# First keys and first q of an attention and FFN kernel: fewer low halves, four pieces, a part of the mask first, more filler matmuls, and a new table of units

## The chip, the cores and the metric

The kernel runs as one program on all 8 cores of one Trainium2 chip. The metric is the device time of the slowest core in microseconds (us), the median of several runs. Each core takes 1024 of the 8192 rows and computes alone; all of them read the same weights.

## The reference, cut to what matters

```python
x = x + xattn(layernorm(x), ctx, ctx, mask, Wq, Wk, Wv, Wo)     # 16 heads of 32, 154 keys
x = x + ffn(layernorm(x), W1, b1, A1, B1, R1, W2, b2, A2, B2, R2)
# xattn: q,k,v = einsum(...); attn = q.k / sqrt(32); attn = where(mask == 0, -inf, attn)
#        p = softmax(attn); o = p.v; out = einsum('bsd,ed->bse', o, Wo)
# ffn:   _mole(relu(_mole(x, W1, ...)), W2, ...), _mole = x.W + b + routed LoRA of 3 experts, rank 8
```

All of it is fp32. x is (4, 2048, 512), the context (4, 154, 512).

## The kernel before, in words

Each fp32 product is made of three fp32r products: an operand is split in a high half (a copy in fp32r, made by ScalarE, "ACT") and a low half (operand minus high half, a subtraction by VectorE, "DVE", or GpSimd, "POOL"), and TensorE ("PE") adds high x high, high x low and low x high. So 12 matmuls of 128x512 make one q projection for one group of four heads (`Q`), 12 of 128x256 one key projection (`K`), 12 a value projection (`V`) or an output projection (`Y`), 15 the product of the probabilities with the values (`PV`). `M` makes the column means of Wq in plain fp32 (two records a matmul in the trace), with which DVE centres Wq (`centre`), so that the layer norm's mean needs no subtraction of its own. The variance is taken from the rows of x by DVE (`stats`: three small instructions), POOL raises it to the power -1/2 (`power`, line 1748), and the result scales the scores.

The attention runs over 32 units u (2 tiles of 512 rows x 4 head groups x 4 blocks of 128 rows). A unit has these parts:
- PE `score(u)` (line 564): two pairs of matmuls, 128x308, one pair for two heads. Each pair waits until DVE has read the same bank of unit u-1.
- DVE `read_scores(u)` (line 1449): four instructions that scale, add the mask's bias and take the maximum. Then `invert(u-1)`.
- ACT `exps(u)` (line 1095): four exponentials with their sums.
- POOL `normalise(u)` (lines 1817, 1819).
- PE `transpose_probs(u-3)` (lines 574, 577), three units later, and ACT and DVE make its high and low halves (`probs_hi`, `probs_lo`).

Beside the units, four tables written out by hand say what else each engine does at step u, always in that order: `PLAN` (the units of PE: M, K, Q, V, PV, Y, X; the engines take their results at step u+1), `PREPARE_HI` (ACT), `PREPARE_LO` (DVE), `POWERS` and `POOL` (POOL). Each engine's instructions run in order; a wait holds all that is behind it. `WARM` gives numbers of filler matmuls (`warm`, line 880: 128x128, fp32, two records each) before M0, before K0, after K0 and after Q0.

The start, up to the first score: SP issues the loads in one row (lines 482 to 494): Wq group 0, context, Wk group 0, four parts of x transposed, rows of x, mask, then Wk, Wq and rows of x of the groups 1 to 3, Wv and the rest. PE: fillers, M0, fillers, K0, Q0, `score(0)`. ACT: high halves, last of them the keys of group 0 (eight copies, 32x154) and q (two copies, 64x512). DVE: low halves, then the keys of group 0 (eight subtractions, line 1294), stats of the first 128 rows, the low halves of q (two subtractions, 64x512), the bias from the mask of all four blocks (line 1378), `read_scores(0)`. POOL: `power` of the first rows, then the low halves of Wk groups 1 and 2 (line 1756), then the units. `K1` waits for the low half of Wk group 1.

The keys of a group lie in two places for each head, one for each half of the partitions; q lies in them as high half in one half of the partitions and low half in the other, and which half is which goes by the pair of heads.

At the end of the first projections SP waits for the fourth Q of tile 0 (line 506) and loads the second tile of x transposed (line 507).

Of the kernel before, what the change touches and what calls it, by code (L numbers as in the profile page):

```python
# [21 lines left out]
P = 128  # L22
# [15 lines left out]
SUB = TILE // P  # L38
# [6 lines left out]
Q = 32  # L45
# [18 lines left out]
def raw(ap):  # L64
# [20 lines left out]
    13: [("Q", 1, 0, 0)],  # L85
    14: [("Q", 1, 0, 1)],
    15: [("Q", 1, 1, 0), ("PV", 0, 2, 0)],
# [7 lines left out]
    24: [("Q", 1, 3, 0), ("Q", 1, 3, 1)],  # L95
# [14 lines left out]
    0: [("wq", 1), ("wk", 3)],  # L110
    1: [("wq", 2), ("wv", 0), ("wv", 1), ("wv", 2)],
    3: [("wv", 3), ("wq", 3), ("lora", 0)],
# [4 lines left out]
    10: [("xT", 1, 1), ("xT", 1, 2)],  # L117
    12: [("xT", 1, 3)],
    13: [("wo", 0)],
    14: [("wo", 1)],  # L120
    15: [("wo", 2)],
# [6 lines left out]
    0: [("centre", 1), ("stats", 0, 1), ("wq", 1), ("stats", 0, 2)],  # L128
    1: [("centre", 2), ("stats", 0, 3), ("wq", 2)],
    2: [("centre", 3)],  # L130
    5: [("wq", 3), ("lora", 0)],
# [3 lines left out]
    12: [("stats", 1, 0)],  # L135
    13: [("stats", 1, 1)],
    15: [("stats", 1, 2)],
    18: [("stats", 1, 3)],
    22: [("ln", 0, "stats")],
    23: [("ln", 1, "stats")],  # L140
    24: [("ln", 0, "norm")],
    25: [("ln", 2, "stats")],
    26: [("ln", 1, "norm"), ("ln", 3, "stats")],
    28: [("ln", 2, "norm")],
    29: [("ln", 3, "norm")],
# [3 lines left out]
    0: [("stats", 0, 1), ("stats", 0, 2)],  # L149
    1: [("stats", 0, 3), ("wk", 3)],  # L150
    13: [("stats", 1, 0), ("stats", 1, 1)],
    15: [("stats", 1, 2)],
    17: [("stats", 1, 3)],
# [17 lines left out]
    22: [("y", 1), ("ln", 1)],  # L171
    23: [("y", 2), ("y", 3)],
    26: [("ln", 2)],
    27: [("ln", 3)],
# [50 lines left out]
def build(nc, xT, x, ctx, mask, Wq, Wk, Wv, Wo, Wf, AR12, Bb, out):  # L225
    with ExitStack() as stack:
# [146 lines left out]
        def z_bank(n):  # L373
            if n == 1:
# [5 lines left out]
                  ["ctx", "wk0", "wk1", "wk2", "wk3", "wq0", "wq1", "wq2", "wq3", "wv", "wo", "xT1", "x1", "x1_again", "mask0", "mask1", "ar", "b",  # L380
# [20 lines left out]
        key0_hi, key0_lo = sem("key0_hi"), sem("key0_lo")  # L401
        zeros = sem("zeros")
# [75 lines left out]
        with nc.Block() as block:  # L478

            @block.sync  # L480
            def _(sp):
# [65 lines left out]
            def _(pe):  # L547
                def score(u):
# [441 lines left out]
            def _(act):  # L990
# [37 lines left out]
                def take(a):  # L1028
# [262 lines left out]
            def _(dve):  # L1291
# [4 lines left out]
                def prepare(a):  # L1296
# [33 lines left out]
                    elif what == "mask":  # L1330
                        mask_bias(a[1])
# [625 lines left out]
```

## Time and profile before

| | us |
|---|---|
| median of 3 runs | 365.75 (365.42 to 366.03) |
| the profiled execution, its own time | 363.73 |
| its span on the slowest core (core 1) | 362.2 |
| spans of the eight cores | 359.7 to 362.2 |
| PE busy on core 1 | 342.2 (94%) |
| DVE busy | 268.1 (74%) |
| ACT busy | 179.4 (50%) |
| POOL busy | 132.4 (37%) |
| attention, up to the first FFN product | about 0 to 137 |

All times of the trace count from the first instruction of that core. Of a row of the timeline the first number is the start, the second the time from the start of the first to the end of the last of its instructions (x how many), and in brackets stands the idle time of the engine before it and what ended it. The ends of matmuls are modelled; a busy row of PE can hold a wait between its matmuls. The granted clock (PEclk) is 1.00 at 2.4 GHz and 0.50 at 1.2 GHz; in a stretch without matmuls the column says only what was granted.

### The profile page before, as it was taken

How to read it: one execution, taken by the hardware profiler on the slowest of the kernel's cores; microseconds unless marked ns; L12 is line 12 of the kernel's file. 1: busy time of each engine (PE TensorE's matmuls, PEld its weight loads, DVE VectorE, ACT ScalarE, POOL GpSimd, SP SyncE). 2: the span in 40 equal slices, each digit the busy share in tenths (PEclk: the TensorE clock that was granted, in tenths of full speed). 3: DMA queues.
4: the chain of work that ended last, by engine and by line, in shares of the span. 5: the costliest groups of instructions: out<-in, count | busy, mean ns of one | idle time of the engine just before them, and what ended most of it. 6: DMA issues, size and time to landing. Idle time of an engine off the chain costs nothing.

```text
span 362.2 us, 5389 instructions; the slowest of 8 cores (359.7 to 362.2 us)
## 1 busy us (share of the span) xinstructions
PE 342.2 (94%) x1651; PEld 277.5 (77%) x1651; DVE 268.1 (74%) x706; ACT 179.4 (50%) x501; POOL 132.4 (37%) x163
## 2 busy tenths in 40 slices
PE   8579998999999999999979999999999999999994
PEld 8477877878888778886667787777877877778773
DVE  3789699998979975589779477486684775846654
ACT  3659999999878995245532302331321413220210
POOL 9248867868657554438500300300303003000000
PEclk9989999999999999999999999999999999999999
DMA  6972709100003030114001002104003030010006
GB/s 140 298 265 74 161 2 279 71 2 1 2 1 118 1 116 2 58 19 158 1 2 58 0 0 65 52 0 119 0 5 113 0 87 31 0 59 2 0 2 232
DMA packets 12364, 23.48 MB, mean 65 GB/s; under 512 B 1104, under 2 KB 3408, under 8 KB 11856
## 3 DMA queue, kind: packets, MB, share of 16 engines
q1 hardware_dynamic: 12336, 23.14, 21.6%
q8 instruction: 14, 0.23, 0.3%
q14 instruction: 14, 0.11, 0.1%
HBM read 20.25 MB, written 2.10 MB: 62 GB/s over the span
## 4 chain that ended last, share of the span: by engine, by line
PE 71%; DVE 12%; DMA 5%; ACT 4%; issue 3%; POOL 2%; SPq 1%; DVEq 0%; ACTq 0%; POOLq 0%
PE bank L866 23%; PE bank L722 20%; PE bank L651 15%; DMA xT_raw<-xT 5%; PE bank L837 4%; PE bank L564 3%; DVE probs L1449 2%; PE bank L744 2%; PE bank L574 2%; ACT probs L1095 2%; DVE xops L1294 2%; DVE xrow L1609 1%; DVE stats L1351 1%; DVE pT L1294 1%; ACT pT L992 1%
## 5 line engine op out<-in xcount | busy, mean ns | idle before, releaser
L866 PE MATMUL bank<-w,hid 128*128 128x512 f32 x336 | 83.1, 392 | 0.0
L866 PEld LDWEIGHTS bank<-w,hid 128*128 128x128 f32 x336 | 62.8, 188 | 14.5
L1862 POOL TENSOR_TENSOR w_raw<-w_raw 128x256 f32<-128x256 f32 x28 | 22.1, 789 | 117.4 <-DMA w_raw<-Wf 115.7
L1188 ACT ACTIVATE hid<-hid_raw 128x512 fp32r<-128x512 f32 x32 | 20.1, 632 | 80.8 <-DVE hid_raw L1502 80.8
L1609 DVE TENSOR_TENSOR xrow<-bank,xrow 128x512 f32<-128x512 f32 x64 | 43.3, 685 | 17.3 <-PE bank L866 15.4
L1095 ACT ACTIVATE probs<-probs,neg_top 128x154 f32<-128x154 f32 x128 | 52.5, 418 | 3.9 <-DVE neg_top L1449 3.8
L722 PE MATMUL bank<-xops,w 128*128 128x512 f32 x210 | 52.8, 392 | 0.5 <-DVE hid_raw L1502 0.5
L722 PEld LDWEIGHTS bank<-xops,w 128*128 128x128 f32 x210 | 39.2, 188 | 9.9 <-DVE hid_raw L1502 1.0
L1449 DVE CUSTOM_DVE_ANT_0 probs<-bank,bias,rstd 128x154 f32<-128x154 f32 x128 | 40.6, 373 | 2.3 <-POOL rstd L1748 0.9
L1817 POOL TENSOR_TENSOR normed<-probs,inv_total 128x512 f32<-128x512 f32 x32 | 33.5, 1046 | 22.1 <-DVE inv_total L1458 21.9
L1502 DVE TENSOR_TENSOR hid_raw<-bank,sum 128x512 f32<-128x512 f32 x32 | 21.9, 689 | 22.6 <-PE bank L744 22.4
L564 PE MATMUL bank<-keys,qT 128*128 128x308 f32 x128 | 27.7, 327 | 5.6 <-DVE qT L1294 3.4
L992 ACT ACTIVATE w<-w_raw 128x512 fp32r<-128x512 f32 (+1 forms) x42 | 22.6, 582 | 18.9 <-POOL w_raw L1862 18.9
L564 PEld LDWEIGHTS bank<-keys,qT 128*128 128x128 f32 x128 | 20.7, 192 | 12.3 <-DVE neg_top L1449 5.7
L1294 DVE TENSOR_TENSOR w<-w_raw,w 128x512 fp32r<-128x512 f32 (+1 forms) x42 | 25.7, 638 | 1.7 <-ACT w L992 1.7
L651 PE MATMUL bank<-xnT,wq 128*128 128x512 f32 x96 | 25.0, 403 | 1.7 <-DVE xnT L1294 1.7
L651 PE MATMUL bank<-pT,vals 128*128 128x512 f32 x96 | 24.5, 399 | 0.5 <-DVE pT L1294 0.5
L1095 ACT ACTIVATION_READ_ACCUMULATOR probs<-probs,neg_top 128x1 f32 x128 | 24.9, 194 | 0.0
L1294 DVE TENSOR_TENSOR pT<-bank,pT 128x512 fp32r<-128x512 f32 x32 | 21.9, 683 | 4.0 <-ACT pT L992 3.7
L1502 DVE TENSOR_TENSOR sum<-bank,sum 128x512 f32<-128x512 f32 x21 | 14.4, 688 | 13.8 <-PE bank L722 13.7
L1556 DVE SCALAR_TENSOR_TENSOR hid<-hid_raw,hid 128x512 fp32r<-128x512 f32 x32 | 22.9, 716 | 1.1 <-ACT hid L1188 1.0
L651 PE MATMUL bank<-wo,oT 128*128 128x512 f32 x96 | 23.3, 395 | 0.0
(144 smaller groups left out, 595.3 us busy)
## 6 DMA issues: line engine op xcount, KB each, us to landing
w_raw<-Wf SPq DMA_DIRECT2D x14, 512.0 KB, 6.0
out<-xrow SPq DMA_DIRECT2D x8, 256.0 KB, 2.4
wq_raw<-Wq SPq DMA_DIRECT2D x4, 256.0 KB, 9.9
wk_raw<-Wk SPq DMA_DIRECT2D x4, 256.0 KB, 10.0
xT_raw<-xT SPq DMA_DIRECT2D x4, 256.0 KB, 10.4
xrow<-x SPq DMA_DIRECT2D x4, 256.0 KB, 10.4
wv_raw<-Wv SPq DMA_DIRECT2D x1, 1024.0 KB, 13.9
xT_raw<-xT SPq DMA_DIRECT2D x1, 1024.0 KB, 7.4
```

The lines of the kernel that those rows point to most:

```text
L564: last = pe.matmul(score_bank[p][:, 0:PAIR], qT[:, g % 2, p, s * P:(s + 1) * P], keys[:, g, p, j, :], start=(j == HI), stop=(j == LO))
L651: last = pe.matmul(place[:, 0:cols], *pairs[n], start=(n == 0), stop=(n == len(pairs) - 1))
L722: last = pe.matmul(place[:, :], weights(i, c), moving(k, c), start=(start and n == 0), stop=(read and n == 5))
L866: done = pe.matmul(place[:, :], hid(p, 2 * t + i)[:, a, s * P:(s + 1) * P], w2(p, i, b), start=(i == 0 and m == 0), stop=(i == 1 and m == ...
L992: return nc.scalar.activation(place, source, ACT.Copy)
L1095: last = nc.scalar.activation(own, own, ACT.Exp, bias=neg_top[:, u % DEPTH, h:h + 1], scale=-1.0, accum_out=total[:, u % DEPTH, h:h + 1])
L1294: return nc.vector.tensor_tensor(place, whole, raw(high), ALU.subtract)
L1449: last = nc.vector.tensor_tensor_reduce(out=probs[:, u % DEPTH, h, :], in0=score_bank[h // 2][:, cols], in1=bias[:, t, s, :], scale=rstd[: ...
L1502: nc.vector.tensor_tensor(place[:, :], psum[:, :], other[:, :], ALU.add).then_inc(done, 1)
L1556: nc.vector.scalar_tensor_tensor(out=hid(p, block)[:, LO, :], in0=whole(p, block), scalar=0.0, in1=raw(hid(p, block)[:, HI, :]), op0=ALU.m ...
L1609: nc.vector.tensor_tensor(xrow[t][:, s, :], psum[:, :], xrow[t][:, s, :], ALU.add).then_inc(y2_added, 1)
L1817: nc.gpsimd.tensor_tensor(own[:, 0:HG * P].rearrange("p (h k) -> p h k", h=HG), probs[:, u % DEPTH, :, 0:P], inv.to_broadcast([P, HG, P]), ...
```

## The change

What it does:
- The low halves of the first keys (K0) are made for four of the eight places; those whose q half is the low one keep their zeros.
- The first q is taken in four pieces (64x256) by ACT and DVE in place of two (64x512). ACT's third and fourth piece wait for DVE's first and second. `score(0)` and `score(1)` need the first two pieces, `score(2)` the others. On DVE all of it now stands before the stats of the first rows.
- The mask of the first 128 rows is loaded alone (the other three quarters after Wq of group 1), and its bias is made alone before `read_scores(0)`; the bias of the other three blocks comes after it.
- `WARM` goes from [6, 11, 0, 0] to [18, 17, 0, 2], and 8 fillers come after `score(1)` (two records each).
- `PLAN` and the other tables give units, preparations and powers to other steps, and `HALVES_FIRST` and `EXPS_FIRST` change the order inside some steps of ACT and DVE.

```diff
 PLAN = {
-    0: [("M", 1), ("K", 1), ("K", 2)],
-    1: [("M", 2)],
+    0: [("M", 1), ("K", 1)],
+    1: [("M", 2), ("K", 2)],
     2: [("Q", 0, 1, WHOLE)],
-    3: [("K", 3)],
-    4: [("Q", 0, 2, WHOLE)],
-    6: [("V", 0), ("V", 1)],
-    7: [("Q", 0, 3, 0), ("Q", 0, 3, 1)],
+    3: [("Q", 0, 2, WHOLE)],
+    4: [("K", 3)],
+    5: [("V", 0)],
+    6: [("V", 1)],
+    7: [("Q", 0, 3, WHOLE)],
...
-    13: [("Q", 1, 0, 0)],
-    14: [("Q", 1, 0, 1)],
-    15: [("Q", 1, 1, 0), ("PV", 0, 2, 0)],
+    13: [("Q", 1, 0, WHOLE)],
+    14: [("Q", 1, 1, 0)],
+    15: [("PV", 0, 2, 0)],
...
-    26: [("PV", 1, 0, 0), ("PV", 1, 0, 1)],
-    27: [("X", 0, 0)],
-    28: [("X", 0, 1)],
-    29: [("PV", 1, 1, WHOLE)],
+    26: [("PV", 1, 0, WHOLE), ("X", 0, 0)],
+    27: [("X", 0, 1)],
+    28: [("PV", 1, 1, 0)],
+    29: [("PV", 1, 1, 1)],
...
 POWERS = {
-    0: [("stats", 0, 1), ("stats", 0, 2)],
-    1: [("stats", 0, 3), ("wk", 3)],
+    0: [("stats", 0, 1), ("stats", 0, 2), ("stats", 0, 3)],
+    1: [("wk", 3)],
...
 POOL = {
     0: [("key1",)],
-    1: [("wv", 0), ("wv", 1)],
-    2: [("wv", 2)],
-    3: [("wv", 3)],
+    2: [("wv", 0), ("wv", 1), ("wv", 2), ("wv", 3)],
+    4: [("wq", 3)],
...
-WARM = [6, 11, 0, 0]
-WARM_IN = {}
-HALVES_FIRST = []
-EXPS_FIRST = []
-STAGES_FIRST = []
+WARM = [18, 17, 0, 2]
+WARM_IN = {1: 8}
+HALVES_FIRST = [5, 16, 24, 25, 31]
+EXPS_FIRST = [23]
+STAGES_FIRST = [8]
...
+        def q0_piece(k):
+
+            return slice(k % 2 * HALF, (k % 2 + 1) * HALF), slice(k // 2 * 2 * P, (k // 2 + 1) * 2 * P)
...
-                sp.dma_start(mask_in[:, 0, :, :], mask_rows[0]).then_inc(loaded["mask0"], 16)
+                sp.dma_start(mask_in[:, 0, 0, :], mask_rows[0, :, 0, :]).then_inc(loaded["mask_first"], 16)
...
-                        if s == 0:
+                        if u == 0:
+                            pe.wait_ge(q0_lo, p + 1)
+                        if u == 2 or (s == 0 and u > 0):
                             pe.wait_ge(lo["Q"], 2 * number(("Q", t, g)) - 1 + p)
...
+                        if n == 1:
+                            for k in range(4):
+                                rows, cols = q0_piece(k)
+                                if k >= 2:
+                                    act.wait_ge(q0_lo, k - 1)
+                                copy(qT[rows, 0, k % 2, cols], psum[rows, cols]).then_inc(hi["Q"] if k >= 2 else q0_hi, 1)
+                            return
...
-                            for nth, (place, rows) in enumerate(key_blocks(0)):
-                                dve.wait_ge(key0_hi, nth // 2 * 2 + 2)
+                            blocks = list(key_blocks(0))
+                            for h in range(HG):
+
+                                place, rows = blocks[2 * h + h // 2]
+                                dve.wait_ge(key0_hi, 2 * h + 2)
                                 last = less(place[:, LO, :], psum[rows, 0:KEYS], place[:, HI, :])
-                                if nth == HG - 1:
+                                if h == 1:
                                     last.then_inc(key0_lo, 1)
...
                 take(("K", 0))
+                take(("Q", 0, 0, WHOLE))
                 prepare(("stats", 0, 0))
-                take(("Q", 0, 0, WHOLE))
-                prepare(("mask", 0))
+                mask_bias(0, 0, 1)
                 for u in range(ALL_UNITS):
                     read_scores(u)
+                    if u == 0:
+                        mask_bias(0, 1, SUB)
```

## Rows read from the trace of the kernel before

**Rows 1.** The page, part 1: busy us, share of the span, instructions.

```profile
PE 342.2 (94%) x1651; PEld 277.5 (77%) x1651; DVE 268.1 (74%) x706; ACT 179.4 (50%) x501; POOL 132.4 (37%) x163
```

**Rows 2.** Stretches of core 1: length, busy PE, PEld, DVE, ACT, POOL, clock.

```profile
52.10:100.00 47.90, 45.76 (x250) 38.00 (x249) 45.13 (x182) 45.63 (x160) 35.63 (x46) 1.00 0.21 67
100.00:153.00 53.00, 51.76 (x279) 43.21 (x278) 41.13 (x142) 38.65 (x123) 28.89 (x37) 1.00 0.15 50
```

**Rows 3.** Spans and granted clock of two of the cores.

```profile
core 0: 362.1 us, clock 0.990
core 1: 362.2 us, clock 0.994
```

**Rows 4.** Timeline of PE on core 1, from the fillers to the seventh unit.

```profile
5.78 2.98 PE L880 MATMUL bank<-mean_of 128*128 128x128 f32 x22
...
20.20 1.58 PE L564 MATMUL bank<-keys,qT 128*128 128x308 f32 x4 [3.43 <-DVE qT L1294]
21.58 1.91 PE L629 MATMUL bank<-wq_raw,mean_of 128*128 128x128 f32 x8
23.14 3.32 PE L651 MATMUL bank<-ctxT,wk 128*128 128x256 f32 x24
...
28.40 0.91 PE L564 MATMUL bank<-keys,qT 128*128 128x308 f32 x4
...
31.95 1.10 PE L564 MATMUL bank<-keys,qT 128*128 128x308 f32 x4
...
34.08 1.68 PE L651 MATMUL bank<-ctxT,wk 128*128 128x256 f32 x12 [0.47 <-POOL wk L1756]
...
40.98 1.15 PE L564 MATMUL bank<-keys,qT 128*128 128x308 f32 x4
```

**Rows 5.** Timeline of ACT, DVE and POOL on core 1, from 14 to 23 us.

```profile
14.86 2.48 ACT L992 ACTIVATE keys<-bank 32x154 fp32r<-32x154 f32 x8
15.59 2.62 DVE L1294 TENSOR_TENSOR keys<-bank,keys 32x154 fp32r<-32x154 f32 x8
17.36 1.21 ACT L992 ACTIVATE qT<-bank 64x512 fp32r<-64x512 f32 x2
18.24 0.69 DVE L1351 BATCH_NORM_STATS2 stats<-xrow 128x6 f32<-128x512 f32 x1
...
19.37 1.41 DVE L1294 TENSOR_TENSOR qT<-bank,qT 64x512 fp32r<-64x512 f32 x2
19.43 0.56 POOL L1748 TENSOR_TENSOR rstd<-var_eps,minus_half 128x1 f32<-128x1 f32 x1 [8.56 <-DVE var_eps L1338]
19.95 2.75 POOL L1756 TENSOR_TENSOR wk<-wk_raw,wk 128x512 fp32r<-128x512 f32 x2
...
20.82 0.75 DVE L1378 TENSOR_SCALAR bias<-mask_in 128x616 bf16<-128x616 int32 x1
```

**Rows 6.** Microseconds of core 1 around the first score; clock third from last.

```profile
19.00:20.00 1.00, 0.00 (x0) 0.00 (x0) 0.93 (x3) 0.22 (x1) 0.57 (x2) 1.00 1.07 416
...
21.00:22.00 1.00, 1.00 (x5) 1.00 (x5) 0.96 (x4) 0.00 (x0) 1.00 (x2) 0.50 1.13 368
```

**Rows 7.** Timeline of PE on core 0: second fillers, first q, the third score.

```profile
6.29 4.43 PE L880 MATMUL bank<-mean_of 128*128 128x128 f32 x22
...
12.42 2.97 PE L651 MATMUL bank<-xnT,wq 128*128 128x512 f32 x12
...
27.24 0.91 PE L564 MATMUL bank<-keys,qT 128*128 128x308 f32 x4
```

**Rows 8.** Timeline of PE on core 3: second fillers.

```profile
4.94 2.62 PE L880 MATMUL bank<-mean_of 128*128 128x128 f32 x22
```

**Rows 9.** Timeline of SP on core 1: the load that follows the fourth Q.

```profile
52.10 0.35 SPq L507 DMA_DIRECT2D xT_raw<-xT  x1
```

**Rows 10.** The same load on core 0.

```profile
50.97 0.35 SPq L507 DMA_DIRECT2D xT_raw<-xT  x1
```

**Rows 11.** Waits of PE, core 1, 0 to 170 us: in total, times, longest.

```profile
PE bank L564 <- DVE neg_top L1449: 1.5, 5, 0.4
```

More of the change, by code:

```diff
@@ L109 @@
 PREPARE_HI = {
-    0: [("wq", 1), ("wk", 3)],
-    1: [("wq", 2), ("wv", 0), ("wv", 1), ("wv", 2)],
-    3: [("wv", 3), ("wq", 3), ("lora", 0)],
+    0: [("wq", 1)],
+    1: [("wk", 3), ("wq", 2), ("wv", 0), ("wv", 1), ("wv", 2)],
+    2: [("lora", 0)],
+    3: [("wv", 3), ("wq", 3)],
     4: [("lora", 1)],
@@ L116 @@
     9: [("xT", 1, 0)],
[L117 to L121, printed above, removed]
+    10: [("xT", 1, 1)],
+    11: [("xT", 1, 2)],
+    12: [("xT", 1, 3), ("wo", 0), ("wo", 1)],
+    14: [("wo", 2)],
     18: [("wo", 3)],
@@ L127 @@
 PREPARE_LO = {
[L128 to L131, printed above, removed]
+    0: [("centre", 1), ("stats", 0, 1), ("stats", 0, 2), ("wq", 1)],
+    1: [("stats", 0, 3), ("centre", 2)],
+    2: [("centre", 3), ("wq", 2)],
+    5: [("lora", 0)],
     9: [("mask", 1)],
@@ L134 @@
     11: [("xT", 1, 1)],
-    12: [("stats", 1, 0)],
-    13: [("stats", 1, 1)],
+    12: [("stats", 1, 0), ("stats", 1, 1)],
     15: [("stats", 1, 2)],
     18: [("stats", 1, 3)],
-    22: [("ln", 0, "stats")],
+    22: [("ln", 0, "stats"), ("ln", 0, "norm")],
     23: [("ln", 1, "stats")],
[L141 to L145, printed above, removed]
+    25: [("ln", 1, "norm")],
+    26: [("ln", 2, "stats"), ("ln", 3, "stats")],
+    29: [("ln", 2, "norm"), ("ln", 3, "norm")],
 }
 POWERS = {
-    0: [("stats", 0, 1), ("stats", 0, 2)],
-    1: [("stats", 0, 3), ("wk", 3)],
-    13: [("stats", 1, 0), ("stats", 1, 1)],
-    15: [("stats", 1, 2)],
-    17: [("stats", 1, 3)],
+    0: [("stats", 0, 1), ("stats", 0, 2), ("stats", 0, 3)],
+    1: [("wk", 3)],
+    12: [("stats", 1, 0)],
+    14: [("stats", 1, 1), ("stats", 1, 2)],
+    18: [("stats", 1, 3)],
 }
@@ L156 @@
     0: [("key1",)],
-    1: [("wv", 0), ("wv", 1)],
-    2: [("wv", 2)],
-    3: [("wv", 3)],
+    2: [("wv", 0), ("wv", 1), ("wv", 2), ("wv", 3)],
+    4: [("wq", 3)],
     5: [("lora", 1)],
-    6: [("lora", 2)],
-    7: [("lora", 3)],
+    7: [("lora", 2), ("lora", 3)],
     10: [("xT", 1, 2)],
     11: [("xT", 1, 3)],
-    14: [("wo", 0)],
-    15: [("wo", 1)],
-    16: [("wo", 2)],
+    12: [("wo", 0)],
+    13: [("wo", 1), ("wo", 2)],
     19: [("wo", 3)],
@@ L170 @@
     21: [("ln", 0)],
[L171 to L174, printed above, removed]
+    22: [("y", 1), ("ln", 1), ("y", 2)],
+    24: [("y", 3)],
+    25: [("ln", 2)],
+    26: [("ln", 3)],
     29: [("wf", 0)],
@@ L1373, in shift, with mask_bias @@
                                             rstd[:, TILES + 1, s:s + 1], -1.0, ALU.mult, ALU.mult).then_inc(shift_ready, 1)
-                def mask_bias(t):
-                    dve.wait_ge(loaded[f"mask{t}"], 16)
-                    nc.vector.tensor_scalar(bias[:, t, :, :], mask_in[:, t, :, :], 0, MASKED,
+                def mask_bias(t, first, stop):
+                    dve.wait_ge(loaded["mask_first" if stop == 1 else f"mask{t}"], 16)
+                    nc.vector.tensor_scalar(bias[:, t, first:stop, :], mask_in[:, t, first:stop, :], 0, MASKED,
                                             ALU.is_equal, ALU.mult).then_inc(bias_ready, 1)
@@ L1399, in take @@
                     psum, n = bank_of(key), number(key)
-                    if a != ("K", 0):
+                    if a != ("K", 0) and a[:3] != ("Q", 0, 0):
                         dve.wait_ge(hi[a[0]], 2 * n - 1 if a[0] == "Q" else n - 1 if a[0] == "K" else n)
@@ L1414, in take @@
                         g = a[2]
+                        if n == 1:
+                            for k in range(4):
+                                rows, cols = q0_piece(k)
+                                other = q0_piece(k + 1)[0]
+                                dve.wait_ge(*((hi["Q"], k - 1) if k >= 2 else (q0_hi, k + 1)))
+                                less(qT[other, 0, k % 2, cols], psum[rows, cols], qT[rows, 0, k % 2, cols]).then_inc(
+                                    lo["Q"] if k >= 2 else q0_lo, 1)
+                            return
                         less(qT[HALF:P, g % 2, 0, :], psum[0:HALF, :], qT[0:HALF, g % 2, 0, :]).then_inc(lo["Q"], 1)
```

15 lines of the change are left out of this document (9 added, 6 removed).

## Prediction

> **What bounds the kernel now.** I read the page's busy shares first, then the stretches, the cores, and last the timelines of the first 60 us. PE is busy 342.2 of 362.2 us [rows 1], so only some 20 us are to be had, and the change touches no matmul of the FFN. In the attention PE and its feeders are close together: from 52.1 to 100 us PE is busy 45.8, ACT 45.6 and DVE 45.1 of 47.9 us; from 100 to 153 us PE is busy 51.8 of 53.0 and the others have room [rows 2]. So up to about 100 us a gain must reach PE, ACT and DVE alike, and after that PE alone counts. The start is where PE waits: 3.43 us of idle time ahead of the first score [rows 4], and then half clock (1.2 GHz) for some microseconds: the granted clock is 1.00 at 19 us and 0.50 at 21 us [rows 6]. Core 1 is the slowest (362.2) and core 0 is next (362.1) [rows 3], but they lost their time in different places: core 1 issues the load that follows the fourth Q at 52.10 us, core 0 at 50.97 [rows 9, 10]. What matters is the slowest core, so I make the sum for both.
>
> **First keys and first q.** On DVE eight key subtractions go to four. They took 2.62 us, 0.33 each [rows 5], but they follow ACT's eight copies (2.48 us, from 14.86 to 17.34), so DVE ends one subtraction after ACT, at 17.7 in place of 18.21: 0.5 us. Then q stands first. ACT's q copies begin at 17.36. A piece of 64x256 isn't in the trace; between 32x154 at 0.33 and 64x512 at 0.70 on DVE, and 0.31 and 0.60 on ACT [rows 5], it is 0.43 and 0.39 (bounds 0.33 and 0.70, and 0.31 and 0.60). With a hand-over of 0.05 the first piece is ready at 18.2 and the fourth, as each of ACT's later copies waits for DVE, 2.2 us after the first copy began: 19.55. So the first score starts at 18.25, not 20.20: 2.0 us earlier.
>
> In the profile DVE's price has a part that doesn't shrink with the columns (0.33 for 154, 0.70 for 512) [rows 5]. The Trainium skill, VectorE: DVE Perf Modes, section on the TRN2 errata, says the same of operands in SBUF: a fixed latency for each instruction, which speaks against cutting q in pieces; by it the two added pieces cost some 0.3 us of DVE. The chain above holds that already.
>
> **What it is paid with.** The stats of the first rows (0.69 for the first instruction, 1.1 in all) come behind q: they began at 18.24 and now begin at 19.6. POOL's power began at 19.43 [rows 5] and now begins at 20.7, 1.3 us later. Queued behind it on POOL stand the low halves of Wk groups 1 and 2 (2.75 us for two, after 0.56 of power) [rows 5]. The first of them is what K1 waits for: 20.7 + 0.5 + 1.35 gives 22.6 us. The first DVE read needs power as well: 21.3, against 21.60 before, since the one-block bias (a quarter of the 616 columns that took 0.75 [rows 5]; 0.2 to 0.4) hides under power. The other three quarters (0.4 to 0.75, I take 0.6) then stand ahead of `centre`, stats and Wq of group 1, covered by PE's wait.
>
> So PE does the first score and M1 from 18.25 to about 19.7 and is then **idle until 22.6**, 2.9 us. The old gap of 3.43 us is not removed, it is moved behind M1.
>
> **The fillers.** A filler record takes 0.12 us at full clock (22 in 2.62) [rows 8]; on core 0, where the clock rose late, 0.20 (22 in 4.43) [rows 7]. Ahead of K0 there were 17 fillers and now there are 35: 36 records more, 4.3 us. On core 1 the old ones ended at 8.76 [rows 4] and PE waited after them, so the new end is 13.1, K0 ends at 14.6, and ACT, busy with x, takes the keys at 14.86 as before: nothing lost. On core 0 the old ones ended at 10.72 and q at 15.4 [rows 7]. With the gaps between fillers gone its clock should rise sooner, so I take 12.9 for the new end, 14.4 for K0 and 17.2 for q: 1.8 us later than before. That spends most of what the pieces win there: copies of q start at 17.25, K1 at 22.5.
>
> The eight fillers after score(1) are 16 records, 1.9 us. They are covered only if PE would wait there for the Wq of the last groups. By the order of loads that data is in well before M2's old place, and M2's new place is later than the old one, so I charge all 1.9 (bounds 0.5 to 1.9).
>
> From K1 to score(2): K1, K2, score(1) and M2 took 28.40 - 23.14 = 5.26 us [rows 4]; I take 5.2, and 7.1 with the fillers. Core 1: 22.6 + 7.1 = 29.7 against 28.40, 1.3 later. Core 0: 22.5 + 7.1 = 29.6 against 27.24 [rows 7], 2.3 later.
>
> **Steps 2 to 7.** Both tables give PE the same units there (three Q, K3, V0, V1), only in another order. Before, it took from 28.40 to 52.10, 23.7 us on core 1 and 50.97 - 27.24 = 23.7 on core 0 [rows 4, 7, 9, 10]. In it lie three stalls: the third score after score(0) has 1.10 in place of about 0.75 (0.35), K3 waits 0.47 for POOL's low half, and the score after the empty step 5 waits 0.2 and has 1.15 (0.65) [rows 4]. The new table has no empty step there and puts K3 a step later, so these 1.5 us should go. New risk: POOL makes all four low halves of Wv in one row at step 2, four times 1.3 us, with normalise(3) behind them and T(3) and V0 waiting; by my walk they are ready 0.2 to 0.5 us ahead. I take 1.6 less a stall of 0.1: **1.5 us back**, bounds 0.5 and 1.9.
>
> **Steps 8 to 31.** ACT and DVE have the same work in the new tables (only when is changed), and in 52 to 100 us they are the bound [rows 2]. What can be won is PE's waits for DVE's read after a short step: 1.5 us in five waits [rows 11], and about as much again inside the scores. Two or three of these places get a longer unit before them (the whole Q at 13, the PV half at 28). I take 0.8, bounds 0 and 1.8. The new order of ACT and DVE inside steps 5 to 31 I take at nothing; its cover is that each moved item still comes a step before its reader, and if it is gone it costs one item, 0.5 us.
>
> **The clock** is the term that decides. Before, it fell after 3.43 us of idle time [rows 4, 6]; the score then took 1.58 in place of 0.91 and M1 1.91 [rows 4], some 1.5 us in all on core 1. The new gap of 2.9 us, with little work between it and the one after q, is nearer to that row than to none, so I take a fall on most cores, and K1, score(1) and the fillers partly at 1.2 GHz: 1.2 us, bounds 0 and 2.
>
> In this trace the fall comes after the engine stood idle. The Trainium skill, TensorE: Matmul & The Clock Gate, Part 1, says that the throttled state is the default and activity releases it; by that rule the 35 fillers at the start keep the clock up through Q0 and say nothing for the gap after M1.
>
> **Sum**, slowest core by its own time. Core 0: +2.3 (score(2)) +1.2 (clock) -1.5 (steps 2 to 7) -0.8 (later) = +1.2, so 363.3. Core 1: +1.3 +1.2 -1.5 -0.8 = +0.2, so 362.4. The slowest goes from 362.2 to 363.3: +1.1. The profiled execution took 363.73 and would take 364.8; the median of the runs lies 2.0 above it, so the **forecast is 366.8 us**. About 0.2%, 0.7 us, is what a measurement of this kernel can tell from no change.
>
> **The rivals.**
> - *The clock holds* through the gap after M1, or the gap is shorter. For it: the gap is shorter than 3.43, and the fillers stand before it. Against: it is only 0.5 us shorter. Then 1.2 us less: 365.6, own range 364.7 to 366.4.
> - *The early score pays in full* (the other side). K1 isn't held: POOL has the low half of Wk 1 sooner because stats slip into DVE's waits between pieces, PE's gap stays under 1.5 us, and the fillers after score(1) lie in a wait for Wq's last group. Then core 1 keeps the 2.0 us of the first score, core 0 at least its cold stretch, and with 1.5 back in steps 2 to 7 and 0.8 later, less 2 for fillers at the start, about -2: 363.7. It decides from the point where K1 starts before 21.3. Against it: power stands before Wk in POOL's queue [rows 5], and the code leaves that.
> - *POOL holds the transposes.* The row of four Wv halves puts normalise(3) behind T(3)'s place, from the point where it slips by over 0.5 us, and each following unit finds POOL late: +1.7 on the forecast, 368.5.
> - *The change doesn't do what it says*: the first score doesn't come earlier, because q's pieces wait for each other. Then start and rest cancel: 365.7.
>
> **How the numbers follow.** Forecast 0.40 (366.8, own range 365.8 to 368.0; of it same 0.10, slower 0.30), clock holds 0.30 (faster 0.10, same 0.17, slower 0.03), pays in full 0.18, POOL 0.08, no effect 0.04. Faster 0.28, same 0.31, slower 0.41. The range for 8 in 10 reaches from the middle of the case that pays in full to just under the POOL case: 363.8 to 368.2.
>
> **What would show it.** First score on core 1 near 18.3; q pieces near 0.4 each; power near 20.7; PE idle ahead of K1 until about 22.6 and released by POOL's Wk; clock 0.50 somewhere in 21 to 27 us; score(2) near 29.7, or later by 1.2; the load after the fourth Q near 52.1 on core 0; scores at 40 us without a wait; no wait of PE on POOL's normed or Wv. Wrong if K1 starts by 21.3, if the clock stays at 1.00, or if the order of the later steps moves PE's idle time after 52 us by more than 2 us either way.

## The result and the profile after

The changed kernel takes 367.46 us (median of 10 runs, 365.98 to 368.89) against 365.55 us (10 runs, 364.3 to 366.27): ratio 1.005, 95% interval 1.0035 to 1.0066. It is 1.9 us slower. The forecast was 366.8 with a range of 363.8 to 368.2, and a rise of 1.1: the time lies in the range, 0.7 above the forecast. The profiled execution took 367.17 us; its slowest core has a span of 365.4. In some executions, whatever the kernel, the cores of one die or both show a lower granted clock than the rest and take several us longer; such cores and executions are left out everywhere below, and of `wk_first`'s profile only cores 2 to 5 are used.

The page of the changed kernel, part 1, answers to [rows 1]:

```profile
PE 350.2 (96%) x1707; PEld 286.0 (78%) x1707; DVE 267.5 (73%) x704; ACT 179.1 (49%) x503; POOL 134.2 (37%) x164
```

PE has 56 records more, all of them fillers (36 + 16 + 4), and is busy 8 us more (core 6 here, core 1 in rows 1): fillers and half clock count as busy. Spans and clock of three cores, for [rows 3]:

```profile
core 0: 363.7 us, clock 0.987
core 1: 363.2 us, clock 1.000
...
core 6: 365.4 us, clock 0.985
```

Core 1 never ran at half clock in this execution and is still 1.0 us slower than before. PE on core 1, for [rows 4] (start, duration, engine, line, operation; in brackets the idle time ahead and what ended it):

```profile
18.29 0.98 PE L568 MATMUL bank<-keys,qT 128*128 128x308 f32 x4 [1.17 <-DVE qT L1305]
...
24.16 0.73 PE L568 MATMUL bank<-keys,qT 128*128 128x308 f32 x4
24.73 1.95 PE L884 MATMUL bank<-mean_of 128*128 128x128 f32 x16
26.51 1.89 PE L633 MATMUL bank<-wq_raw,mean_of 128*128 128x256 f32 x8
28.05 1.78 PE L655 MATMUL bank<-ctxT,wk 128*128 128x256 f32 x12
29.67 0.72 PE L568 MATMUL bank<-keys,qT 128*128 128x308 f32 x4
```

On this core the first score comes 1.9 us sooner, the third (29.67) 1.3 us later. (In the mean over the cores the first score comes only 0.6 us sooner, 17.72 against 18.34.) On the other cores the clock fell behind the wait for K1. Core 6, PE, the same place:

```profile
22.05 1.94 PE L655 MATMUL bank<-ctxT,wk 128*128 128x256 f32 x12 [2.50 <-POOL wk L1780]
23.79 1.23 PE L568 MATMUL bank<-keys,qT 128*128 128x308 f32 x4
24.81 2.83 PE L884 MATMUL bank<-mean_of 128*128 128x128 f32 x16
27.48 1.89 PE L633 MATMUL bank<-wq_raw,mean_of 128*128 128x256 f32 x8
29.03 1.77 PE L655 MATMUL bank<-ctxT,wk 128*128 128x256 f32 x12
30.64 0.72 PE L568 MATMUL bank<-keys,qT 128*128 128x308 f32 x4
```

The same sixteen records take 2.83 in place of 1.95. Yet both cores issue the load behind the fourth Q at nearly one time. The queue of SP, core 1 and then core 0 (core 6 has the same 52.45), for [rows 9, 10]:

```profile
52.47 0.35 SPq L509 DMA_DIRECT2D xT_raw<-xT  x1
```

```profile
52.45 0.35 SPq L509 DMA_DIRECT2D xT_raw<-xT  x1
```

Core 1 had its first score 0.6 us after core 6 (18.29 and 17.68). From there it takes 11.4 us to the third score where core 6 takes 13.0, and 34.2 to the load where core 6 takes 34.8. So of the 1.6 us that the full clock gives PE, 0.6 are left at the load, and another chain takes the rest. DVE and ACT on core 6:

```profile
20.81 0.38 DVE L1471 CUSTOM_DVE_ANT_0 probs<-bank,bias,rstd 128x154 f32<-128x154 f32 x1 [0.64 <-DVE bias L1389]
...
22.01 1.40 DVE L1389 TENSOR_SCALAR bias<-mask_in 128x462 bf16<-128x462 int32 x1
23.33 0.68 DVE L1316 TENSOR_TENSOR wq_raw<-bank,wq_raw 128x512 f32<-128x512 f32 x1
...
26.57 0.37 DVE L1471 CUSTOM_DVE_ANT_0 probs<-bank,bias,rstd 128x154 f32<-128x154 f32 x1
...
31.23 0.38 DVE L1471 CUSTOM_DVE_ANT_0 probs<-bank,bias,rstd 128x154 f32<-128x154 f32 x1 [1.13 <-PE bank L568]
```

```profile
27.29 0.42 ACT L1106 ACTIVATE probs<-probs,neg_top 128x154 f32<-128x154 f32 x1 [2.29 <-DVE neg_top L1471]
```

The second read (26.57) does not wait for score(1), which was done at 25.0: DVE comes to it late, behind a bias of 1.40 us. ACT idles 2.29 us for it, and from 32 to 52 us ACT is busy 19.8 of 20 us, so that what it lacks by then is not caught up. The third read waits 1.13 us for PE. Two chains, of nearly the same length, end here one after the other: PE's to the third score, and DVE's to the second read.

To compare kernels, I cut the spans of the profiled executions into four stretches, each a mean over the eight cores: to DVE's first read, from there to the load behind the fourth Q, from there to Z(0) (first of line 694, now 698), and the rest. Every number is a difference of two starts in the timelines. "Falls" counts the cores whose last stretch is over 228.0 us; without a fall it takes 227.0 to 227.8.

| kernel | first read | to the load | to Z(0) | to the end | falls |
|---|---|---|---|---|---|
| before | 19.87 | 30.94 | 82.63 | 227.61 | 2 |
| after | 20.85 | 31.47 | 82.93 | 228.46 | 5 |
| start_only | 20.75 | 32.94 | 82.69 | 227.62 | 2 |
| tables_only | 19.87 | 30.30 | 83.03 | 229.02 | 6 |
| no_late_fill | 20.38 | 31.30 | 83.27 | 228.78 | 7 |
| old_fill | 20.26 | 31.16 | 83.03 | 228.44 | 4 |
| mask_whole | 20.93 | 31.47 | 83.18 | 228.68 | 7 |
| stats_first | 19.98 | 30.91 | 83.19 | 227.98 | 3 |
| after_tail_fill | 20.75 | 31.65 | 82.95 | 227.41 | 0 |
| before_tail_fill | 20.32 | 30.50 | 82.50 | 227.12 | 0 |
| mended | 21.02 | 30.47 | 83.00 | 227.34 | 0 |
| tables_tail | 20.40 | 30.14 | 83.19 | 227.51 | 0 |
| keys_four_tail | 20.17 | 30.86 | 82.45 | 227.16 | 0 |

Single stretches scatter by 0.3 us or so between executions (the first by when the loads land), so of all runs I also take the mean of the eight spans ("mean span", against the kernel before in the same series). Such a mean has a standard error of 0.1 to 0.2 us, less than the slowest core's. For the changed kernel it is 363.99 over 10 runs, and 361.3, 361.9 and 361.5 for the kernel before in three series: +2.4. The changed kernel did not run in those series, and the kernel before differs by 0.6 us between them; so what a run gives against the changed kernel, or against a run of another series, is known to some 0.3 us only.

### The profile page after: what moved, and what is told of

Read it like the earlier page. It is cut to its first block, busy times and chain, and to the rows that moved or that the text cites. A ratio compares the mean times of both kernels' runs of the same rounds, so it can differ in the third digit from the quotient of the medians.

```text
span 365.4 us, 5506 instructions; the slowest of 8 cores (362.5 to 365.4 us)
## 1 busy us (share of the span) xinstructions
PE 350.2 (96%) x1707; PEld 286.0 (78%) x1707; DVE 267.5 (73%) x704; ACT 179.1 (49%) x503; POOL 134.2 (37%) x164
## 4 chain that ended last, share of the span: by engine, by line
PE 67%; DVE 16%; ACT 6%; issue 5%; POOL 4%; DVEq 0%; POOLq 0%; ACTq 0%
PE bank L870 22%; PE bank L726 20%; PE bank L655 10%; DVE probs L1471 4%; PE bank L884 4%; PE bank L841 4%; ACT probs L1106 3%; PE bank L748 2%; DVE pT L1305 2%; DVE xops L1305 2%; POOL normed L1841 1%; PE bank L568 1%; DVE xrow L1631 1%; PE bank L578 1%; DVE qT L1305 1%
## 5 line engine op out<-in xcount | busy, mean ns | idle before, releaser
L1886 POOL TENSOR_TENSOR w_raw<-w_raw 128x256 f32<-128x256 f32 x28 | 22.6, 806 | 117.8 <-DMA w_raw<-Wf 116.2
L726 PE MATMUL bank<-xops,w 128*128 128x512 f32 x210 | 55.3, 406 | 0.4 <-DVE hid_raw L1524 0.4
L726 PEld LDWEIGHTS bank<-xops,w 128*128 128x128 f32 x210 | 41.0, 196 | 10.4 <-DVE hid_raw L1524 1.1
L1841 POOL TENSOR_TENSOR normed<-probs,inv_total 128x512 f32<-128x512 f32 x32 | 33.8, 1058 | 19.6 <-DVE inv_total L1480 19.2
L568 PE MATMUL bank<-keys,qT 128*128 128x308 f32 x128 | 26.7, 322 | 1.1 <-DVE qT L1305 0.6
L996 ACT ACTIVATE w<-w_raw 128x512 fp32r<-128x512 f32 (+1 forms) x42 | 22.6, 582 | 10.6 <-POOL w_raw L1886 10.6
```

The lines of the kernel that those rows point to most:

```text
L568: last = pe.matmul(score_bank[p][:, 0:PAIR], qT[:, g % 2, p, s * P:(s + 1) * P], keys[:, g, p, j, :], start=(j == HI), stop=(j == LO))
L726: last = pe.matmul(place[:, :], weights(i, c), moving(k, c), start=(start and n == 0), stop=(read and n == 5))
L996: return nc.scalar.activation(place, source, ACT.Copy)
L1841: nc.gpsimd.tensor_tensor(own[:, 0:HG * P].rearrange("p (h k) -> p h k", h=HG), probs[:, u % DEPTH, :, 0:P], inv.to_broadcast([P, HG, P]), ...
L1886: nc.gpsimd.tensor_tensor(own[:, to, :], own[:, one, :], own[:, two_, :], op).then_inc(w1_sums, 1)
```

## The experiments

Theory A: PE's path (its wait for K1, the late fillers, the clock) decides the start. Theory B: DVE's queue and then ACT decide it. Theory C came up between the first series and the second: the clock falls in the FFN. All kernels compute the whole reference; fillers write to banks that nobody reads.

**The start alone, the tables alone.**

```diff
 start_only:   the changed kernel with PLAN, PREPARE_HI, PREPARE_LO, POWERS, POOL and
               the three lists of the kernel before
 tables_only:  the kernel before with these eight of the changed kernel
```

> The changed kernel with the old unit tables: new start (four key lows, q in pieces ahead of the stats, split mask, all new fillers), old order of work from step 0 on. Theory A (PE's path decides: its wait for POOL's low half of Wk 1, the fillers behind score(1), the clock): the start costs core 0 2.3 + 1.2 us and nothing is given back, so 368 to 369. Theory B (DVE's queue, then ACT, which is busy without a gap from 32 us on, decide; PE's idle time and fillers before 32 us are free): the new start delays ACT by the 0.9 us that the mask costs more on DVE and by about 1 us of later stats, 367 to 368, and the tables that are gone cost under 0.5.

> The kernel before with the new unit tables alone (PLAN, PREPARE, POWERS, POOL and the three lists), old start, old fillers. Theory A: 2.3 us back by the sum of the prediction (1.5 in steps 2 to 7, 0.8 later), so 363.3. Theory B: ACT is bound from 32 us on whatever the order, and K2 and Wk 3 moved to step 1 leave ACT idle before its second exps: 365 to 366, within 0.2% of the kernel before.

start_only: 1.0079 (1.0059 to 1.0100), mean span +2.7. tables_only: 1.0037 (1.0019 to 1.0056), mean span +1.2. Both parts alone make the kernel slower. The start costs 0.9 us up to the first read and 2.0 behind it, and nothing later. The tables give 0.6 back up to the load on the old start (1.5 on the new one: 32.94 to 31.47), lose 0.4 up to Z(0) and 1.4 in the FFN, whose code is the same. That last loss is in no theory so far. start_only does not decide between A and B: its median of 367.7 lies in B's range (367 to 368), but the kernel before was faster in this series, and 1.0079 times its 365.55 us of the first one is 368.4, in A's (368 to 369). For tables_only A (363.3) is off by 3 us, and B (within 0.2% of the kernel before) is short of the 0.37% that came.

One core of start_only shows what the clock costs there. On core 7 it is 1.00 from 20 to 28 us, on the seven others 0.77 to 0.79; core 7 takes 31.63 us from its first read to the load, the others 33.10 to 33.14. That is 1.5 us.

**The fillers.**

```diff
 no_late_fill:
-WARM_IN = {1: 8}
+WARM_IN = {}
 old_fill: the same, and
-WARM = [18, 17, 0, 2]
+WARM = [6, 11, 0, 0]
```

> The changed kernel without the eight fillers after score(1) (16 records, 1.95 us at 2.4 GHz on core 1, 2.83 on core 6). Theory A: they stand on PE's path to score(2), so it comes 1.9 us sooner, 365.5; the clock may stay at 1.2 GHz longer and take 0.5 of it back. Theory B: read(1) on DVE is held by DVE's own queue (it starts at 26.6 to 27.2, score(1) ends at 24.9 to 25.0), so 367.3, no difference over 0.4 us.

> The changed kernel with the fillers of the kernel before (6 ahead of M0, 11 behind it, none later). Theory A: q ends 1.2 us sooner on cores other than core 1, and 1.9 us of late fillers go; 365.0 or a little less on these, core 1 as without the late fillers: 365.3. Theory B: keys, q and stats come 1.2 us sooner on seven cores, nothing on core 1: 366.7 to 367.2.

no_late_fill: 1.0071 (1.0044 to 1.0099), mean span +2.3. old_fill: 1.0065 (1.0040 to 1.0089), mean span +1.5. Taking 2 to 2.8 us of fillers off PE gains nothing that shows in the whole (mean span 0.1), against theory A. The third score did come sooner (27.8 to 29.1 on seven cores, 29.7 to 31.3 in the changed kernel), but PE then waits further on. Core 4 of no_late_fill, PE:

```profile
31.33 0.73 PE L568 MATMUL bank<-keys,qT 128*128 128x308 f32 x4
...
33.01 3.04 PE L655 MATMUL bank<-xnT,wq 128*128 128x512 f32 x12 [0.41 <-DVE wq L1305]
...
38.42 0.73 PE L568 MATMUL bank<-keys,qT 128*128 128x308 f32 x4
...
39.86 3.03 PE L655 MATMUL bank<-wv,ctxT 128*128 128x512 f32 x12 [0.17 <-DVE qT L1305]
```

Between score and Q at 31.33 and 33.01, and between score and V0 at 38.42 and 39.86, lie 0.5 and 0.4 us more than in the changed kernel (34.00 to 35.17 and 40.60 to 41.63 on core 6); the rows name DVE's low halves of Wq 2 and of q.

The mean of the eight cores hides two groups, though. From the first read to the load cores 3 to 7 of no_late_fill take 30.8 to 30.9 us, where five cores of the changed kernel take 31.6 with the same bias and the same fall of the clock: 0.8 us of the fillers were on the path. Cores 0 to 2 take 32.0 to 32.2. Core 1 waits 1.18 us for a load of Wq. Cores 0 and 2 lose their time at 44 us, where the new tables have put the low half of Wq 3 on POOL. Core 0, where the subtraction for `ar` is slow, and core 6, where it is not:

```profile
44.57 2.62 DVE L1305 TENSOR_TENSOR ar<-ar_raw,ar 128x560 fp32r<-128x560 f32 x1
...
45.28 1.30 POOL L1806 TENSOR_TENSOR wq<-wq_raw,wq 128x512 fp32r<-128x512 f32 x1
```

```profile
43.61 1.05 DVE L1305 TENSOR_TENSOR ar<-ar_raw,ar 128x560 fp32r<-128x560 f32 x1
...
44.84 1.29 POOL L1806 TENSOR_TENSOR wq<-wq_raw,wq 128x512 fp32r<-128x512 f32 x1
```

The same subtraction takes 0.73 or 0.74 us on all 32 cores of the four profiled kernels with the old tables. With the new ones it takes 2.58 to 2.65 on 10 of 80 cores (two each of tables_only, no_late_fill and old_fill, one each of four others, none of the changed kernel's profile) and 0.80 to 1.06 on the rest. Where it is slow, the load comes some 1.2 us later than on other cores of the same kernel (32.04 against 30.8 here). That POOL's instructions beside it are the cause is argued from the rows; no run moves Wq 3 back alone.

The old fillers give 0.9 us of mean span against the changed kernel, 0.6 of it up to the first read. Six cores of old_fill take 30.8 to 31.0 us from the first read to the load, whether their clock from 20 to 28 us was 1.00, 0.79 or 0.57: with the late fillers gone DVE's chain holds there, and the clock costs 0.15 us at most.

**The wait for K1 and the mask.** The timelines had shown a bias of 462 columns at 1.40 us, where 616 took 0.75 [rows 5]. Its neighbour on POOL, core 6 of the changed kernel:

```profile
21.86 1.29 POOL L1780 TENSOR_TENSOR wk<-wk_raw,wk 128x512 fp32r<-128x512 f32 x1
```

DVE's instruction, begun at 22.01, ends at 23.41, 0.26 us behind POOL's (23.15).

```diff
 wk_first, POOL:
-power(0, 0, 1)
 prepare(("wk", 1))
+power(0, 0, 1)
 prepare(("wk", 2))
 mask_whole: one load and one bias of all four blocks, ahead of read_scores(0)
-mask_bias(0, 0, 1)
+mask_bias(0, 0, SUB)
-if u == 0: mask_bias(0, 1, SUB)
```

> The changed kernel with POOL making the low half of Wk 1 ahead of the first power. PE's idle time ahead of K1 should go from 2.5 to about 0.8 us and score(1) come 1.7 us sooner; power ends 0.2 to 0.3 later, and with it DVE's first read. Theory A (PE's path decides): 1.5 us faster than the changed kernel, 365.7. Theory B (DVE's queue, then ACT): read(1) on DVE comes 0.2 to 0.3 later, so no gain, 367.3 to 367.7.

> The changed kernel with the mask of the first token tile loaded and turned into a bias in one piece ahead of the first read, as before: one DVE instruction of 0.75 us that lies in the 0.64 us in which DVE waits for the power, in place of 0.23 there and 1.40 after the first read. Theory A: DVE's queue there is covered by PE's wait for Wk 1, so 367.3 as it was. Theory B: read(1) and all of ACT behind it come 1.2 us sooner; 366.2 to 366.6.

wk_first: 1.0021 (0.9994 to 1.0048), mean span +1.0. mask_whole: 1.0023 (0.9997 to 1.0049), mean span +2.15; its ratio shows more than its spans, 0.26 us of that for the reason in the last section, the rest within the interval. On cores 2 to 5 of wk_first the stretch from the first read to the load takes 29.8 to 30.3 us, against 31.47. The bias there, core 4, with POOL's instruction ahead of it:

```profile
20.26 1.29 POOL L1780 TENSOR_TENSOR wk<-wk_raw,wk 128x512 fp32r<-128x512 f32 x1
...
21.64 0.40 DVE L1389 TENSOR_SCALAR bias<-mask_in 128x462 bf16<-128x462 int32 x1
```

POOL is done at 21.55, and the same 462 columns take 0.40. So 1.0 us of the 1.40 was spent waiting for POOL. The Trainium skill, SBUF — State Buffer, section "SBUF: two separate sides", says that DVE (in some of its instructions) and GpSimd share a pair of ports under an exclusive lock, held for a whole instruction by the one that starts first; the rows agree, 0.40 alone and until 0.26 us behind POOL's end otherwise.

mask_whole did its part on DVE (0.47 us for 616 columns, the second read 4.4 to 4.8 us behind the first in place of 5.75), but the stretch to the load stays at 31.47 and the mean span falls by 0.2 only: B's 1.2 us did not come, since the third score still came at 30.1 to 31.3. Two cores of after_tail_fill (below), where the bias happened to take 0.40, agree: 31.4 and 31.5 us against 31.6. wk_first shortens both at once: K1 starts 1.75 us sooner against the first read (19.93 and 20.44 on core 4; 22.05 and 20.81 on core 6 of the changed kernel), and the bias is 1.0 shorter. The mean granted clock of all runs rises from 0.990 to 0.995, as the fall at the start is gone too. It gives 1.4 us of mean span. Neither A nor B holds alone: **PE's chain to the third score and DVE's chain to the second read are nearly equally long, and each covers what is taken off the other.** In the changed kernel PE's is the longer by 0.8 us: off it 0.8 can be had (31.6 to 30.8, no_late_fill), off DVE's alone 0.1 to 0.2, off both 1.8 (29.8, wk_first).

**Stats ahead of q.**

```diff
-take(("Q", 0, 0, WHOLE))
 prepare(("stats", 0, 0))
+take(("Q", 0, 0, WHOLE))
```

> The changed kernel with the stats of the first rows back ahead of the four q pieces on DVE. Power, and with it POOL's low half of Wk 1 and DVE's first read, come 0.6 to 1.8 us sooner than in the changed kernel, the first score 1.1 later. If the order of stats and q is what the start costs, this gives 0.8 us or more of the 1.9 back: 366.5. If the mask beside POOL (1.40 in place of 0.40 us) and the fall of the clock in the FFN are the rest, no more than 0.5: 367.

stats_first: 1.0032 (1.0005 to 1.0059), mean span +0.95. Both chains begin sooner: the first read by 0.9 us in the mean, K1 with it, behind 1.0 us of idle time in place of 2.5 (core 5), and the mean granted clock is 0.995 here too. It gives 1.4 us of mean span; the ratio shows 0.7.

The bias takes 1.49 to 1.51 beside POOL on six cores. On cores 1 and 3 it falls into a gap of POOL. Core 1:

```profile
20.46 0.40 DVE L1389 TENSOR_SCALAR bias<-mask_in 128x462 bf16<-128x462 int32 x1
...
20.72 1.29 POOL L1780 TENSOR_TENSOR wk<-wk_raw,wk 128x512 fp32r<-128x512 f32 x1 [0.26 <-ACT wk L996]
```

Those two cores take 30.2 us from the first read to the load, five of the others 30.9 to 31.0 (core 5 has the slow `ar`, 32.1). So with K1 early the bias beside POOL costs 0.7 us, in one execution of one kernel.

**The clock in the FFN.** PE waits some 2 us for the routed gates of the second token tile. Core 6 of the changed kernel:

```profile
182.80 0.64 PE L713 MATMUL bank<-ident,zs 128*96 128x128 f32 x4 [2.21 <-DVE zs L1622]
183.20 2.49 PE L726 MATMUL bank<-xops,w 128*128 128x512 f32 x6
...
186.90 4.69 PE L726 MATMUL bank<-xops,w 128*128 128x512 f32 x12 [0.36 <-DVE hid_raw L1524]
```

and core 1 of the same execution:

```profile
183.11 0.64 PE L713 MATMUL bank<-ident,zs 128*96 128x128 f32 x4 [2.19 <-DVE zs L1622]
183.51 1.63 PE L726 MATMUL bank<-xops,w 128*128 128x512 f32 x6
...
186.16 3.03 PE L726 MATMUL bank<-xops,w 128*128 128x512 f32 x12 [0.56 <-DVE hid_raw L1524]
```

The same work takes 2.49 and 4.69 in place of 1.63 and 3.03. Core 6 in single microseconds (the clock is third from last: 0.50 is 1.2 GHz, 1.00 is 2.4 GHz):

```profile
185.00:186.00 1.00, 1.00 (x4) 0.67 (x2) 0.00 (x0) 0.00 (x0) 0.00 (x0) 0.50 0.00 0
...
189.00:190.00 1.00, 1.00 (x3) 0.77 (x3) 0.90 (x3) 0.07 (x1) 0.00 (x0) 0.50 0.00 0
191.00:192.00 1.00, 1.00 (x6) 0.83 (x5) 0.00 (x0) 0.00 (x0) 0.00 (x0) 1.00 0.00 0
```

```diff
 after_tail_fill and before_tail_fill, PE, ahead of turn_zs(2):
+pe.wait_ge(y2_added, 3)
+for _ in range(7): pe.matmul(b_bank[:, 0:P], mean_of, mean_of, start=True, stop=True)
```

> The changed kernel with seven fillers (14 records, 1.7 us) in PE's wait for the routed gates of the second token tile, at 181 us (2.2 us of idle time), writing into a bank that is not in use. The profiles show 1.4 to 2.9 us more behind 135 us on 20 of 32 cores with the new tables and on 4 of 16 with the old ones, and the granted clock falls there behind this wait. Theory C (a fall of the clock in the FFN, made more frequent by the new tables, is the larger part of the loss): no core falls there, every core takes 227.2 us from Z(0) on, and the kernel is 1.2 us or more faster than without, 366.0. Theory B: the loss sits in the first 35 us, and the FFN's fall is as frequent on the slowest core either way: 366.8 or more, and as much gained on the kernel before.

> The kernel before with the same seven fillers at the same place. Theory C: 2 of 8 cores fell there, so it gains on few of them, 0.3 to 0.8 us: 364.8 to 365.3, less than the changed kernel gains. If both gain alike, the tables do not make the fall more frequent.

after_tail_fill: 0.9998 (0.9977 to 1.0019), mean span +0.9. before_tail_fill: 0.9956 (0.9932 to 0.9980), mean span -0.7. Core 6 of after_tail_fill:

```profile
180.22 1.73 PE L941 MATMUL bank<-mean_of 128*128 128x128 f32 x14
182.56 0.64 PE L713 MATMUL bank<-ident,zs 128*96 128x128 f32 x4 [0.61 <-DVE zs L1625]
182.96 1.62 PE L726 MATMUL bank<-xops,w 128*128 128x512 f32 x6
```

With the fillers no core falls there, in any of five kernels (40 cores); without them 4 of 16 fell with the old tables and 32 of 48 with the new ones (wk_first left out). (The expectation says 20 of 32 for the first four; counted again by the bound of 228.0 us it is 22.) That the fall costs time, and that the fillers remove it, is shown: the mean span gains 1.5 us on the changed kernel and 0.7 on the old one, so by the mean some 0.8 us of the loss is this. The times do not show that difference: by the ratios the changed kernel gains 1.9 us and the old one 1.6, where 0.3 to 0.8 had been expected for it, since the slowest core of either is often one that fell. That the new tables make the fall more frequent rests on the mean spans and on the counts. Part of the loss in the last stretch is no fall: with the fillers it takes 227.3 to 227.5 with the new tables and 227.1 to 227.2 with the old ones.

**What is left of the tables, a mended kernel, and one part alone.**

```diff
 tables_tail:     tables_only with the fillers ahead of turn_zs(2)
 mended:          wk_first with the same fillers, and
-WARM_IN = {1: 8}
+WARM_IN = {}
 keys_four_tail:  before_tail_fill with the four key lows of the change
```

> The kernel before with the new unit tables and the seven fillers at 181 us. The tables alone were 0.37% slower; if all of that is the more frequent fall of the clock in the FFN, they are now level with the kernel before with those fillers (ratio 0.996). By the prediction's terms (1.5 and 0.8 us back) the ratio would be 0.990. If the tables cost time before 135 us as well, it is 0.999.

> The changed kernel with three parts mended: POOL's Wk 1 ahead of power, no late fillers, seven fillers in the wait at 181 us. If the causes add up (1.1 by the spans of all cores for the first, 0 to 0.5 for the second, 1.5 for the third, of the changed kernel's 1.9 to 2.4), it is level with the kernel before or 0.3 us faster: 365.3 to 365.8 against 365.6. If PE's idle time was the cause all along, it is faster by over 1 us.

> The kernel before with four key lows in place of eight and the seven fillers at 181 us; nothing else of the change. DVE, which has a full queue from the keys to the first read, comes to stats, q and the first read 0.5 us sooner where ACT's copies don't hold it, and power is earlier with it. DVE's queue decides: 0.4 us faster than the fillers alone, ratio 0.9945 to 0.995. If PE or the loads decide: 0.9955, as the fillers alone.

tables_tail: 0.9969 (0.9950 to 0.9988), mean span -0.2, against 0.9956 and -0.7 without the tables: they gain nothing even when the clock is held in the FFN. The 0.5 us that they lose by the mean span is more than the scatter of either run, but the two ran in different series. mended: 0.9983 (0.9961 to 1.0004), mean span +0.3: from 1.005 to level, as the sum said. Without the late fillers PE there waits for a load, which they had covered. Core 3 of mended:

```profile
27.39 3.51 PE L633 MATMUL bank<-wq_raw,mean_of 128*128 128x256 f32 x8 [4.23 <-DMA wq_raw<-Wq]
```

Five of its eight cores wait there, for 0.5 to 4.2 us; in no_late_fill, where K1 is late, two do. keys_four_tail: 0.9962 (0.9941 to 0.9983), mean span -1.2 against -0.7. The mean span speaks for the 0.4 us expected, over two series; the ratio does not show it: unclear. The fastest are before_tail_fill and keys_four_tail, 0.4% faster than the kernel before; they beat both.

## Why the prediction was right, and where it was not

The time came out inside the range by a compensation; the rise was 1.9 us where 1.1 had been forecast. The steps:

- **First score, stats, power, K1: right on core 1.** Predicted for it 18.25, 19.6, 20.7, K1 22.6; measured 18.29, 19.54, 20.72, 22.65. PE was idle 2.5 us ahead of K1 (2.9 predicted, as score and M1 took longer). The pieces of q take 0.445 on DVE (1.78 for four) and 0.42 on ACT; cutting costs DVE 0.37 us, where the prediction's estimate from the Trainium skill, VectorE: DVE Perf Modes, section on the TRN2 errata, was 0.3.
- **The third score: right on core 1** (29.67, predicted 29.7); 30.65 on core 0 against 29.6, the clock included 30.8. The clock fell on seven cores of eight.
- **First read: right on core 1, and the largest part of the loss on the others.** It came at 21.42 there (21.3 predicted), but in the mean over the cores 1.0 us later than before (20.85 against 19.87). The prediction had this only as the 1.8 us that core 0's q would lose by the fillers. By the runs its causes are the early fillers and the stats behind q: old_fill brings 0.6 us of it back, stats_first 0.9, each known to some 0.3 us.
- **Fillers charged whole: too much.** They do delay the third score by 1.95 to 2.83 us, but up to the load they cost 0.8 on five cores where 1.9 had been charged (bounds 0.5 and 1.9). In the whole kernel their removal gains nothing, as two other cores get the slow `ar`, one waits for Wq, and the FFN's fall comes on 7 cores. The sentence that Wq's last groups are in well before was wrong as well: with K1 early, five cores wait for them.
- **The clock at the start, 1.2 us: half of it in the changed kernel.** Core 1, where it stayed at 1.00, is 0.6 us shorter than core 6 from the first score to the load. In start_only it is worth 1.5 and without the late fillers 0.15 at most. What the step took for one path were two; the start's loss also came over DVE, with a bias of 1.40 us where I had 0.6 (bounds 0.4 and 0.75) and called it covered by PE's wait.
- **The start as a whole: near, by luck.** 3.5 predicted for core 0 and 2.5 for core 1; start_only has 2.7 to 2.9. In the changed kernel the terms for the fillers and the clock, added up along one path, were too large, and DVE's chain was not in the sum.
- **Steps 2 to 7: right.** 1.5 back (bounds 0.5 and 1.9); 1.47 measured on the new start, and 0.64 on the old one, where two of the eight cores have the slow `ar` (the six others 1.0). No wait for POOL's normed or Wv up to 52 us.
- **Steps 8 to 31: wrong sign.** 0.8 back predicted (bounds 0 and 1.8), 0.3 lost (82.63 to 82.93). The waits that were to go did go, but others came. Waits of PE on core 6 from 52 to 135 us, for [rows 11]:

```profile
PE bank L581 <- DVE pT_left L1305: 1.3, 2, 1.1
PE bank L655 <- DVE pT L1305: 0.8, 3, 0.3
PE bank L578 <- POOL normed L1843: 0.2, 1, 0.2
```

The one of 1.1 us ends at 76.0 us: DVE has the low halves of a q, 1.41 us, ahead of those that the transpose waits for.

```profile
73.82 1.41 DVE L1305 TENSOR_TENSOR qT<-bank,qT 64x512 fp32r<-64x512 f32 x2
...
75.25 0.69 DVE L1305 TENSOR_TENSOR pT_left<-bank,pT_left 128x512 fp32r<-128x512 f32 x1
...
76.00 0.33 PE L581 MATMUL bank<-ident,normed 128*128 128x128 f32 x1 [1.06 <-DVE pT_left L1305]
```

Here "The new order of ACT and DVE I take at nothing" was the failing sentence; a lost cover cost twice the 0.5 us that it allowed, and in other runs the slow `ar` 1.2.
- **The FFN: missing.** "The change touches no matmul of the FFN" left it out of the sum. The clock fell there on 5 cores in place of 2; +0.85 us in the mean, and 2.8 on core 6, which is why core 6 was the slowest.
- **Outside the spans: missing.** 0.26 us, below.

The mean span rose by 2.4 us, of which the slowest core's shows 0.7 less, since the fillers and the common waits bring the cores nearer together (slowest minus mean 1.6 us, before 2.0 to 2.5); with 0.26 outside that gives the 1.9.

Of the rivals, *the clock holds* was tested by core 1: 0.6 us up to the load, not 1.2. *The early score pays in full* was half right in wk_first and stats_first: with K1 sooner 1.4 us come back, not 3, and its point (K1 before 21.3) is met in wk_first's four cores. *POOL holds the transposes* did not happen in the profile of the changed kernel up to 52 us. *The change doesn't do what it says* fell with core 1's first score, 1.9 us sooner.

What stays open: why the FFN's fall is more frequent with the new tables. The wait ahead of it has nearly one length per kernel, on all cores: 2.12 us with the old tables, 2.2 in the changed kernel, 2.46 in tables_only, though the code there is the same. Its length does not decide: mask_whole, with the new tables, waits 2.12 or 2.13 us as the old tables do, and seven of its eight cores fell; and in one kernel some cores fall and some do not.

## What to carry to other kernels

Before an item is moved or a gap closed, look at the second-longest chain, here DVE's queue: two chains of nearly one length each hide what is taken from the other, and only an edit that shortens both shows in full. Look at the single cores too: a mean can hide that some gain and others lose. Where two engines share a port, cost an instruction by what runs beside it, not by its columns alone. And add up the whole kernel in stretches after an edit of its first part: the clock of TensorE, and the price of one more load, are paid in places that the diff doesn't touch.

## What was not expected of the hardware

- A DVE instruction from int32 to bf16 within SBUF took 0.40 us alone and 1.40 beside POOL's subtraction; the first-rows piece took 0.23 alone and 0.57 beside it. The subtraction for `ar`, 0.74 us in the kernel before, took 2.58 to 2.65 on some cores where POOL had the low half of Wq 3 beside it.
- The time outside the slowest core's span (a run's time minus that span, mean over the runs) is 1.75 to 1.81 us in all eight kernels (the changed one among them) that load the mask in two pieces, and 1.52 to 1.55 in the six others, the kernel before among them. One more load and one more semaphore cost 0.26 us there; which of the two, no run tells.
- Waits of 2.1 to 2.5 us are followed by a granted clock of 0.50 on some cores and by 1.00 on others, in one execution of one kernel.
